# The rotary attention of the fourth layer, written out over three pairs of batches at once

### What is the reference?

```python
qk = x @ Wqk + bqk
q = jax.nn.elu(qk[..., :c]) + 1.0
k = jax.nn.elu(qk[..., c:]) + 1.0
q_rope = _rope(q)...                    # 16 heads of 8 channels
k_rope = _rope(k)...
kmean = kh.mean(axis=2)
z = 1.0 / (jnp.einsum('bhnd,bhd->bhn', qh, kmean) + 1e-06)
kv = jnp.einsum('bhnd,bhne->bhde', k_rope, v) / n          # v is x itself
out = jnp.einsum('bhnd,bhde->bhne', q_rope, kv) * z[..., None]
lepe = jax.lax.conv_general_dilated(vt, lepe_w, ...) + lepe_b     # 3 taps along the tokens
h = h + out + lepe
```

### What does the change do?

The loop becomes eight turns written out, and each engine's order is new. In turn b TensorE projects pair b+2, makes the states of pair b+1, the outputs of pair b, and turns the tokens of pair b+3. VectorE adds the bias for pair b+2, masks the states of pair b+1, takes the statistics of pair b-1, rotates pair b+2 and finishes pair b. `xp` has four buffers in place of two, and `qt`, `kvm` and `km` two in place of one; the PSUM tiles keep one. GpSimd's copies of the tokens go, and TensorE reads `xn` with fixed indices. VectorE waits for the convolution's bias on the residual after two pairs are rotated, no longer ahead of the first.

```diff
...
-        xs = s.sb("a3_xs", [T, 2, 2, D])
-        xp = s.sb("a3_xp", [D, 2, 2, T + 2])
+        xp = s.sb("a3_xp", [D, 4, 2, T + 2])
         xb = s.sb("a3_xb", [T, 2, 2, D])
         neg = s.sb("a3_neg", [T, 2, 2, D])
         qk = s.sb("a3_qk", [T, 2, 2, 2, D])
         ro = s.sb("a3_ro", [T, 2, 2, 2, D])
         sw = s.sb("a3_sw", [T, 2, 2, D])
-        qt = s.sb("a3_qt", [D, 4, T])
-        kvm = s.sb("a3_kvm", [D, 2, D])
-        km = s.sb("a3_km", [D, 2, NH])
+        qt = s.sb("a3_qt", [D, 2, 4, T])
+        kvm = s.sb("a3_kvm", [D, 2, 2, D])
+        km = s.sb("a3_km", [D, 2, 2, NH])
         z = s.sb("a3_z", [T, 2, NH])
         at_ = s.sb("a3_at", [T, 2, D])
         p_x = s.ps("a3_p_x", [D, 4, T])
...
             @block.gpsimd
             def _(g):
-                def tokens(n, p, early):
-                    if not early:
-                        g.wait_ge(kv_ps, n - 1)
-                    g.tensor_copy(xs[:, p], xn[:, bass.ds(2 * n, 2), :]).then_inc(xs_ready, 1)
-
                 g.memset(xp[:], 0.0).then_inc(pads, 1)
-                tokens(0, 0, True)
-                tokens(1, 1, True)
                 g.wait_ge(loads, 128)
                 g.tensor_tensor(out=K.h[:], in0=K.h[:], in1=per_tile(lb[:], B), op=ALU.add).then_inc(base_ready, 1)
-                with g.Fori(1, PAIRS // 2) as i:
-                    for p in range(2):
-                        tokens(2 * i + p, p, False)
             @block.vector
             def _(v):
                                                        ALU.add))
                     nc.vector.tensor_scalar(neg[:], xb[:], 0.0, None, ALU.min).then_inc(neg_ready, 1)
-                def rotated(n, p):
+                def rotated(n):
+                    p = n % 2
                     chain = Own(v, own_a, 3 * n + 1)
                     v.wait_ge(exp_ready, n + 1)
+                    if n >= 2:
+                        v.wait_ge(qt_ps, n - 1)
                     nc.vector.scalar_tensor_tensor(out=flat(qk[:, p]), in0=flat(xb[:]), scalar=0.0, in1=flat(neg[:]),
                                                    op0=ALU.max, op1=ALU.add).then_inc(qk_ready, 1)
                     v.wait_ge(qk_ready, n + 1)
                     chain.done(nc.vector.tensor_tensor(ro[:, p], ro[:, p], sw[:], ALU.add))
                     v.sem_inc(ro_ready, 1)
-                def ahead():
-                    biased(0)
-                    rotated(0, 0)
-
-                def body(b, p, first, last):
-                    v.wait_ge(kv_ps, b + 1)
-                    nc.vector.scalar_tensor_tensor(out=kvm[:], in0=p_kv[:], scalar=1.0 / T, in1=per_tile(hmask[:], 2),
+                def states(n):
+                    v.wait_ge(kv_ps, n + 1)
+                    if n >= 2:
+                        v.wait_ge(o_ps, n - 1)
+                    nc.vector.scalar_tensor_tensor(out=kvm[:, n % 2], in0=p_kv[:], scalar=1.0 / T, in1=per_tile(hmask[:], 2),
                                                    op0=ALU.mult, op1=ALU.mult)
                     for u in range(2):
-                        ins = nc.vector.tensor_scalar(km[:, u], hcol[:], p_km[:, u:u + 1], 1.0 / T, ALU.mult, ALU.mult)
+                        ins = nc.vector.tensor_scalar(km[:, n % 2, u], hcol[:], p_km[:, u:u + 1], 1.0 / T, ALU.mult, ALU.mult)
                     ins.then_inc(kvm_ready, 1)
-                    if not last:
-                        biased(b + 1)
-                    chain = Own(v, own_b, 4 * b)
-                    v.wait_ge(o_ps, b + 1)
+
+                def finish(n):
+                    chain = Own(v, own_b, 4 * n)
+                    v.wait_ge(o_ps, n + 1)
                     chain.done(nc.vector.tensor_scalar(z[:], zz, 1e-6, None, ALU.add))
                     chain.done(nc.vector.reciprocal(z[:].rearrange("t u h -> t (u h)"), z[:].rearrange("t u h -> t (u h)")))
                     chain.done(nc.vector.tensor_tensor(at_[:].rearrange("t u (h d) -> t (u h) d", d=DH),
                                                        z[:].rearrange("t u h -> t (u h)").unsqueeze(2)
                                                        .to_broadcast([T, 2 * NH, DH]), ALU.mult))
                     chain.done(nc.vector.tensor_tensor(at_[:], at_[:], p_l[:], ALU.add))
-                    nc.vector.tensor_tensor(K.h[:, bass.ds(2 * b, 2), :], K.h[:, bass.ds(2 * b, 2), :], at_[:],
+                    nc.vector.tensor_tensor(K.h[:, 2 * n:2 * n + 2, :], K.h[:, 2 * n:2 * n + 2, :], at_[:],
                                             ALU.add).then_inc(done, 1)
-                    if not last:
-                        rotated(b + 1, 1 - p)
-                    v.wait_ge(done, b + 2)
+
+                def statistics(n):
+                    v.wait_ge(done, n + 1)
                     for u in range(2):
-                        nc.vector.bn_stats(K.stats[:, bass.ds(2 * b + u, 1), :].rearrange("t b n -> t (b n)"),
-                                           K.h[:, bass.ds(2 * b + u, 1), :].rearrange("t b c -> t (b c)"))
+                        nc.vector.bn_stats(K.stats[:, 2 * n + u, :], K.h[:, 2 * n + u, :])
                 v.wait_ge(loads, 128)
                 for k in range(3):
                     ins = nc.vector.tensor_scalar(diag[:, k], K.ident[:], taps[:, k:k + 1], None, ALU.mult)
                 ins.then_inc(diag_ready, 1)
+                biased(0)
+                rotated(0)
+                biased(1)
+                states(0)
+                rotated(1)
                 v.wait_ge(base_ready, 1)
-                sequences(v, body, ahead, count=PAIRS)
+                for b in range(PAIRS):
+                    if b + 2 < PAIRS:
+                        biased(b + 2)
+                    if b + 1 < PAIRS:
+                        states(b + 1)
+                    if b:
+                        statistics(b - 1)
+                    if b + 2 < PAIRS:
+                        rotated(b + 2)
+                    finish(b)
+                statistics(PAIRS - 1)
             @block.scalar
             def _(act):
-                def transposed(n, p):
+                def transposed(n):
                     act.wait_ge(xt_ps, n + 1)
-                    nc.scalar.activation(xp[:, p, :, 1:T + 1], p_x[:, 0:2], ACT.Copy).then_inc(xp_ready, 1)
+                    if n >= 4:
+                        act.wait_ge(o_ps, n - 3)
+                    nc.scalar.activation(xp[:, n % 4, :, 1:T + 1], p_x[:, 0:2], ACT.Copy).then_inc(xp_ready, 1)
                 def exponential(n):
                     act.wait_ge(neg_ready, n + 1)
                     nc.scalar.activation(neg[:], neg[:], ACT.Exp).then_inc(exp_ready, 1)
-                def ahead():
-                    transposed(0, 0)
-                    exponential(0)
-
-                def body(b, p, first, last):
-                    if not last:
-                        transposed(b + 1, 1 - p)
-                    act.wait_ge(qt_ps, b + 1)
-                    nc.scalar.activation(qt[:], p_t[:], ACT.Copy).then_inc(qt_ready, 1)
-                    if not last:
-                        exponential(b + 1)
+                def turned(n):
+                    act.wait_ge(qt_ps, n + 1)
+                    if n >= 2:
+                        act.wait_ge(o_ps, n - 1)
+                    nc.scalar.activation(qt[:, n % 2], p_t[:], ACT.Copy).then_inc(qt_ready, 1)
                 act.wait_ge(pads, 1)
-                sequences(act, body, ahead, count=PAIRS)
+                for n in range(3):
+                    transposed(n)
+                exponential(0)
+                exponential(1)
+                turned(0)
+                for b in range(PAIRS):
+                    if b + 2 < PAIRS:
+                        exponential(b + 2)
+                    if b + 1 < PAIRS:
+                        turned(b + 1)
+                    if b + 3 < PAIRS:
+                        transposed(b + 3)
             @block.tensor
             def _(pe):
-                def transpose_in(n, p):
-                    pe.wait_ge(xs_ready, n + 1)
+                def transpose_in(n):
+                    if n:
+                        pe.wait_ge(xp_ready, n)
                     for u in range(2):
-                        last = nc.tensor.transpose(p_x[:, u], xs[:, p, u], K.ident[:])
+                        last = nc.tensor.transpose(p_x[:, u], xn[:, 2 * n + u], K.ident[:])
                     last.then_inc(xt_ps, 1)
-                def project(n, p):
+                def project(n):
                     pe.wait_ge(xp_ready, n + 1)
+                    if n:
+                        pe.wait_ge(neg_ready, n)
                     for u in range(2):
-                        last = nc.tensor.matmul(p_q[:, u].rearrange("t n d -> t (n d)"), xp[:, p, u, 1:T + 1], wqk[:],
+                        last = nc.tensor.matmul(p_q[:, u].rearrange("t n d -> t (n d)"), xp[:, n % 4, u, 1:T + 1], wqk[:],
                                                 start=True, stop=True)
```

(64 more changed lines are left out.)

### What did one profiled run look like?

One profiled execution on the slowest core, in us unless ns is written; L12 is line 12 of the kernel. 1 busy time (PEld: TensorE's weight loads), 2 busy tenths in 40 slices (PEclk: granted clock), 3 DMA queues, 4 the chain that ended last, 5 costly groups with the idle time before them and its releaser, 6 DMA issues. The chain is left out here.

```text
span 1544.0 us, 29235 instructions
## 1 busy us (share of the span) xinstructions
PE 864.3 (56%) x9380; PEld 656.7 (43%) x9381; DVE 829.6 (54%) x2815; ACT 481.5 (31%) x1518; POOL 573.2 (37%) x632
## 2 busy tenths in 40 slices
PE   0299573918679188823804225165314999994221
PEld 0166472914568056521503214165302677773110
DVE  3766526435469624556342663556597677773332
ACT  1222231514258045420301112111200788882000
POOL 4233203332257111102763024400011777774774
PEclk9999785969589558955955556577555999997555
DMA  6000010210330221042311202570160444442112
GB/s 185 0 0 0 0 28 20 57 50 2 75 40 4 82 54 23 15 133 80 105 47 50 68 15 75 166 250 0 30 122 14 114 133 132 131 133 64 52 52 61
DMA packets 147753, 102.74 MB, mean 67 GB/s; under 512 B 51120, under 2 KB 133936, under 8 KB 147376
## 3 DMA queue, kind: packets, MB, share of 16 engines
q1 hardware_dynamic: 131504, 68.19, 16.6%
q0 software_dynamic: 16128, 32.99, 8.1%
HBM read 72.82 MB, written 26.21 MB: 64 GB/s over the span
## 5 line engine op out<-in xcount | busy, mean ns | idle before, releaser
L1108 POOL DMA_INDIRECT L_ffn_c_og<-L_ffn_o_dram,L_ffn_dest x160 | 154.4, 965 | 113.6 <-PEq L1099 48.0
L2729 POOL DMA_INDIRECT L_ffn_x_xg<-L_ffn_xn_dram,L_ffn_who x160 | 153.1, 957 | 95.2 <-POOLq L2563 46.8
L2752 PE MATMUL L_ffn_x_p_h<-L_ffn_wgu,L_ffn_x_xgt 128*128 x320 | 102.0, 443 | 0.0
L2856 DVE SCALAR_TENSOR_TENSOR L_ffn_x_hid<-L_ffn_x_sg,L_ffn_x_gate,L_ffn_x_p_h 128x128 f32<-128x128 f32 x160 | 55.6, 347 | 54.1 <-ACT L_ffn_x_sg L2809 52.8
L1139 DVE TENSOR_TENSOR h<-h,L_ffn_c_og 128x128 f32 x96 | 28.4, 296 | 82.7 <-DMA L_ffn_c_og<-L_ffn_o_dram,L_ffn_dest 82.5
L995 POOL DMA_INDIRECT L_ffn_x_xg<-L_ffn_xn_dram,L_ffn_who x48 | 46.5, 970 | 57.3 <-POOLq L991 35.0
L2752 PEld LDWEIGHTS L_ffn_x_p_h<-L_ffn_wgu,L_ffn_x_xgt 128*128 128x128 f32 x320 | 55.7, 194 | 13.5 <-issue 0.8
L2804 ACT ACTIVATE L_ffn_x_xgt<-L_ffn_x_p_t 128x128 f32<-128x128 f32 x160 | 32.1, 293 | 90.1 <-PE L_ffn_x_p_t L2745 90.0
L2809 ACT ACTIVATE L_ffn_x_sg<-L_ffn_x_p_h 128x160 f32<-128x160 f32 x160 | 48.4, 304 | 28.4 <-PE L_ffn_x_p_h L2752 28.0
L1978 POOL DMA_INDIRECT L_ffn_x_xg<-L_ffn_xn_dram,L_ffn_who x40 | 38.4, 959 | 42.8 <-POOLq L1976 31.0
L774 POOL IOTA L_ffn_sort_iota_e<- 128x8 f32 (+1 forms) x3 | 0.4, 145 | 143.9 <-POOLq L1187 58.2
(11 more groups left out here) (536 smaller groups left out, 2618.4 us busy)
## 6 DMA issues: line engine op xcount, KB each, us to landing
L_ffn_o_dram<-L_ffn_x_ob SPq DMA_DIRECT2D x104, 128.0 KB, 1.8
L_ffn_wgu<-in_L_ffn_Wg SPq DMA_DIRECT2D x1, 5120.0 KB, 16.9
L_ffn_wgu<-in_L_ffn_Wu SPq DMA_DIRECT2D x1, 5120.0 KB, 32.4
L_ffn_xn_dram<-L_ffn_xn SPq DMA_DIRECT2D x4, 1024.0 KB, 6.1
L_ffn_wd<-in_L_ffn_Wd SPq DMA_DIRECT2D x4, 1024.0 KB
L_ffn_x_xg<-L_ffn_xn_dram,L_ffn_who POOLq DMA_INDIRECT x248, 2.6
L_ffn_w2a<-in_L_ffn_W SPq DMA_DIRECT2D x5, 512.0 KB, 10.1
L_ffn_c_og<-L_ffn_o_dram,L_ffn_dest POOLq DMA_INDIRECT x160, 2.5
```

What stands on the lines that cost most here:

```text
L1108: g.indirect_dma_start(out=og[:, u, r, :], out_offset=None, in_=o_dram, in_offset=bass.IndirectOffsetOnAxis(ap=dest_c[:, n:n + 1], axis=0) ...
L2729: g.indirect_dma_start(out=xg[:, t % DEEP, u, :], out_offset=None, in_=xn_dram, in_offset=bass.IndirectOffsetOnAxis(ap=route.who[:, U * t ...
L2752: nc.tensor.matmul(p_h[u][:, 0:2 * H], xgt[:, t % 2, u, :], wgu[:, expert(pe, experts, t, u)].rearrange("c e n -> c (e n)"), start=True, s ...
L2856: nc.vector.scalar_tensor_tensor(out=hid[:, u], in0=sg[:, u, 0:T], scalar=gate[:, t % 2, u:u + 1], in1=p_h[u][:, H:H + T], op0=ALU.mult, o ...
```

### How fast was the old version?

| what | before |
|---|---|
| median of three runs | 1541.08 us |
| the profiled execution's own time | 1545.69 us |
| its span in the profile | 1544.0 us |
| the block of the change (first: GpSimd's memset; last: the statistics) | 987.76 to about 1087.5 us |
| busy in the whole span | PE 56%, DVE 54%, POOL 37%, ACT 31% |
| granted TensorE clock, 1000 to 1087.5 us | 0.77 of full speed |
| loads of the expert weights (DMA share) | 1.05 at 1017 to 1028 us, 0.00 from 1039 us |

### What did the forecast say?

It took handshakes between VectorE and TensorE as the bound before, the fuller engine plus remaining waits after. Seven pairs save 30 us, filling costs about 4: 1541.1 - 25.5, about 1516 us, between 1509 and 1526.

### Faster or slower?

The kernel now needs 1.6% less time.

The changed kernel took 1519.85 us (median of four, 1515.47 to 1522.06) beside 1541.19 us for the kernel before (1540.41 to 1547.48): a ratio of 0.9839, with a 95% interval of 0.9808 to 0.9871, so 1.6% faster.

A forecast was written before the change was run, and what follows sets the result against it.

The forecast's parts named there:

- The removed work: GpSimd's copies of tokens, the only arithmetic removed, are off the path; no gain was counted for them.
- The fuller engine: In the layer's pairs, the period falls to the fuller engine's work plus remaining waits: VectorE about 7.3 us, TensorE 6.9.
- The turn: One full turn, a pair's period in the layer, takes 7.7 us after the change; the last seven pairs averaged 11.0 before.
- the wait: TensorE turns a pair's tokens last and projects them first next turn, ScalarE's 0.38 us copy between: about 0.6 us lost.
- The emptying: The layer's last two turns, with no projections left, are short: estimated at 5 and 3.5 us.
- The filling: One more round of rotation and parts of another precede the first pair's end, costing about 4 us.
- The sum: Last seven pairs fall from 76.8 to 47 us, 30 less; after 4 us later filling, 25 to 26 reach the end.
- The other side: In-order queues lock together, each pair keeps an 11.0 us round, filling adds 4 us: 1545 us; no separate chance given.

### Why was the prediction right, and where its steps were off?

**The main cause.** Before the change VectorE waited for TensorE three times in each pair, ahead of adding the bias, of masking the states and of the denominators: 33.7 us over eight pairs. The reason is the place of its largest block of work, joining the exponential and rotating (2.8 us a pair). It stood behind the finish of the previous pair, and TensorE waited there in turn, 31.8 us over eight pairs. After the change rotation and masking for the next pairs stand ahead of the finish, and VectorE's idle time ahead of the three operations falls to 11.4 us, 10.1 of it in the first pair and the last two. The layer, from the first operation of its norm to the first of the next, went from 104.97 to 79.12 us and the kernel from 1541.19 to 1519.85 us. The order is the main cause: moving one call, the rotation, ahead of the finish, with the loop, copies and buffers of before, took the layer to 86.19 us and the kernel to 0.9897 of its time (0.9857 to 0.9937), while writing the pairs out and dropping the token copies in the old order left the layer at 102.95 us and showed no change of the kernel (1.0016, 0.9983 to 1.0050). The other 7.07 us came with the rest of the change, the further look-ahead with its second buffers, the pairs written out and the copies dropped, and their shares in the new order were not taken apart.

**The removed work was off the path, as forecast.** The forecast gave nothing for GpSimd's copies. With the copies and the loop taken away in the old order VectorE kept 33.8 us of waits, and the layer lost 2.02 us.

**The fuller engine sets the turn, but it is the other engine.** The forecast said that a pair's time would fall to the fuller engine's work plus the waits that stay, and that holds. It had TensorE as that engine, at 6.9 us and a wait of 0.6, beside 7.3 for VectorE. The runs show VectorE: a full turn, from one pair's addition to the residual to the next, is 6.89 us, of which VectorE is busy 6.50 and TensorE 5.29, and one more VectorE operation of 0.33 us a turn made it 7.22 with TensorE unchanged.

**The turn was mis-sized: 7.7 us forecast, 6.89 measured.** Both halves of the estimate were too high, and the 7.7 itself lies 0.2 above the larger of them without a row for it. VectorE's 7.0 us of work was the mean of two stretches of 11 us, of which the second held more than one pair (7.16 us); the whole turns up to the seventh pair before show 6.83 to 6.91. After the change it is 6.50, chiefly because operations of different pairs now follow each other, need no wait and start before the one ahead has ended: in one full turn the clipping for pair b+2 starts at 1031.49 us and takes 0.43, and the masking of pair b+1 starts at 1031.83. The Trainium skill, VectorE: DVE Perf Modes, section "Two Vector instructions with no wait between them", says that a held instruction (in the main, one that starts in another group of 32 partitions than the reads or the writes before it) starts only when every earlier Vector instruction has finished. The trace agrees so far as it goes: these tiles all start at the first partition, so none of the operations is held, and the masking starts 0.09 us before the clipping has ended. An operation of 0.42 us by its row, added once to every pair, lengthened the turn by 0.33 us. On TensorE the wait came (0.47 us ahead of each projection) and hides behind VectorE. Its work shrank to 5.29 us as the granted clock of these turns was 1.00 of the full 2.4 GHz, against 0.82 and 0.84 in the stretches of before from which the 6.9 us was read; in whole turns of before the same 38 products took 6.49 to 6.69 us at 0.84 and 7.50 to 7.96 at 0.69 to 0.72.

**The emptying was mis-sized the other way: 8.5 us forecast for the last two pairs, 11.73 measured** (6.49 and 5.24). With no pair left to look ahead to, VectorE waits 3.53 and 2.77 us for these two pairs' outputs, and TensorE waits 2.04 us for the finish of the seventh pair before it begins the eighth's. The clock adds to it: after TensorE had waited 1.58 us for the last rotation, the convolution and outputs of the seventh pair ran at 0.50 (1.2 GHz), and its convolution took 2.93 us against 1.60 in a full turn. The eighth pair's convolution ran at 1.00 again and took 1.67 us, and the clock fell to 0.50 within its outputs.

**The filling, 4 us forecast, cost 4.76.** The first pair's addition came 31.68 us after the layer began against 26.92 before.

**The sum came out closer than its terms.** Five turns shorter by 0.81 us and two pairs longer by 3.2 us in all nearly cancel, so the last seven pairs took 46.18 us against 47 forecast, and the layer lost 25.85 us where 25 to 26 were forecast. That closeness is partly luck. As forecast, nothing behind the layer waited for more: from its end to the end of the kernel are 456.3 us before and 456.6 after. The kernel lost 21.3 us and ended at 1519.85 us instead of 1516; the code ahead of the layer alone, the same in every kernel, varied by 11.3 us over six traces, so this difference cannot be put down to the layer.

**The other side.** The forecast named one way to lose: the in-order queues lock into one another and a pair keeps a whole round. It did not happen in the change, but it does with one buffer for the masked states and turned queries in place of two: turns of 10.01 to 10.25 us and a layer of 100.47 us in the same order. The Trainium skill, Perfetto Trace Analysis, section "Optimization Strategy", says that the same gap repeated on the engine that should be saturated can mean too few buffers. The kernel with single buffers agrees: VectorE idled 3.04 to 3.27 us ahead of the masking in each of its five full turns. The gaps before the change repeated as well, and a different order closed most of them with no buffer added.

**What stays open.** Whether the turn would also have reached 6.89 us at the lower clock was not tried. An estimate from the 6.9 us of busy time that TensorE showed before and its wait of 0.5 us is a turn of about 7.4 us, set by TensorE and not VectorE. The last of the five full turns took 6.89 us at a granted clock of 0.86, but TensorE had no projection left in it.

### What carries over to other kernels?

When two engines with queues in order each idle for the other at some 63% busy (6.9 of 11 us each), look for the largest block of work that does not need what the engine is about to wait for, and see where it stands in the queue: here the rotation moved ahead of the finish gave 18.8 of 25.9 us with no buffer added and no line of arithmetic changed. Here the further look-ahead, with masked states and turned queries one pair early, needed a second buffer for what is made early; with one buffer the look-ahead turned into one long round. Forecast the filling and the emptying on their own: here the filling cost 4.8 us and the last two pairs still took 11.7, while the full turns ran at one engine's own pace. Read an engine's work from whole turns and not from stretches of about that length.

### What did the runs show that was not expected?

- The clock differed with the order of work. The same products ran at a granted clock of 0.79 from the first pair to the seventh before, 0.97 over the five full turns after, and 0.83 to 0.67 in the turns with single buffers. There a longer wait came together with slower work: ahead of the masking 1.3 to 1.5 us were expected and 3.13 measured, as convolution and outputs took 4.03 us in place of 2.40. What makes the clock fall was not tested.
- The whole time is a blunt measure of one layer. In six traces the layer began between 975.99 and 987.33 us although the code ahead of it is the same, and sixteen runs of the kernel before spread from 1537.43 to 1551.67 us. Between two rows of the layer itself, the five other kernels differ from the one before by 2 to 26 us. Each was read in one trace, so how far the layer's own time varies between executions of one kernel is not known.
- In this full VectorE an operation's price was its distance to the next start and not its duration: 0.42 us in its row, 0.33 in the turn.
